# Order of the sixteen denominator matmuls: strip by strip instead of channel block by channel block

### Which function is being tuned?

```python
q = jax.nn.elu(q) + 1.0
k = jax.nn.elu(k) + 1.0
kv = k * v
k_cumsum = jnp.cumsum(k, axis=1)
kv_cumsum = jnp.cumsum(kv, axis=1)
denom = jnp.einsum('bthd,bthd->bth', q, k_cumsum)
denom = jnp.clip(denom, EPS, None)[..., None]
y = q * kv_cumsum / denom
y = y.reshape(Bsz, Tlen, C)
return jnp.einsum('btc,ec->bte', y, Wproj) + bproj
```

### What does the change do?

The two loops of `denominator` are exchanged. The same sixteen matmuls with the same operands, the same start and stop marks and the same semaphore at the end are issued with the token slice `s` outside and the channel block `cc` inside.

```diff
--- before.py
+++ after.py
@@ -908,8 +908,8 @@
                 pe.wait_ge(qk_done, CC * a + CC)
 
                 pe.wait_ge(kv_done, CC * a + CC)
-                for cc in range(CC):
-                    for s in range(TT):
+                for s in range(TT):
+                    for cc in range(CC):
                         last = pe.matmul(M0[s * SEG:s * SEG + SEG, 0:P], head_sum[:, cc, :], qk[:, cc, s * P:s * P + P],
                                          start=(cc == 0), stop=(cc == CC - 1))
                 last.then_inc(den_mm, 1)
```

### What did one profiled run look like?

How to read it: one execution, slowest core, us unless ns; L and a number is a source line. 1 busy time by engine, 2 the same in 40 slices (tenths; PEclk the granted TensorE clock), 3 DMA queues, 4 the chain that set the end, 5 groups by cost and what they waited for, 6 DMA issues and landing times.

```text
span 2427.8 us, 33320 instructions
## 1 busy us (share of the span) xinstructions
PE 2351.3 (97%) x11584; PEld 1953.9 (80%) x11584; DVE 1745.7 (72%) x2721; ACT 1149.6 (47%) x1921; POOL 614.7 (25%) x516
## 2 busy tenths in 40 slices
PE   6769999999999999999999999999999999999997
PEld 5558888888888888888888888888888888888786
DVE  6768777686876869777686876869677686875553
ACT  4334445444554454545444554454545444554543
POOL 2331312312132122312312132122312312132210
PEclk9879999999999999999999999999999999999999
DMA  7333525244353443525244353443525344332331
GB/s 277 118 135 122 178 88 190 101 139 161 105 179 103 146 145 122 196 88 190 100 139 161 105 181 102 149 142 122 195 90 187 102 139 161 105 139 83 109 109 66
DMA packets 83400, 331.85 MB, mean 137 GB/s; under 512 B 11810, under 2 KB 11810, under 8 KB 72738
## 3 DMA queue, kind: packets, MB, share of 16 engines
q1 hardware_dynamic: 83234, 329.72, 39.3%
HBM read 306.61 MB, written 23.07 MB: 136 GB/s over the span
## 4 chain that ended last, share of the span: by engine, by line
PE 94%; DVE 3%; ACT 1%; issue 1%; DMA 1%; POOL 1%; ACTq 0%; POOLq 0%; DVEq 0%; SPq 0%
PE acc L1054 28%; PE h_ps L1038 10%; PE h_ps L1040 9%; PE h_ps L1039 9%; PE m L874 7%; PE m L902 7%; PE m L904 7%; PE m L903 7%; PE m L954 2%; PE m L1010 2%; PE m L1024 1%; PE m L926 1%; PE m L913 1%; PE m L977 1%; PE m L969 1%
## 5 line engine op out<-in xcount | busy, mean ns | idle before, releaser
L775 DVE TENSOR_TENSOR h_lo<-hid,h_hi 128x512 fp32r<-128x512 f32 x256 | 277.0, 1082 | 258.6 <-ACT h_hi L445 258.6
L440 ACT ACTIVATE hid<-h_ps,b 128x512 f32<-128x512 f32 x256 | 176.5, 689 | 585.6 <-PE h_ps L1040 584.9
L1054 PE MATMUL acc<-we_hi,h_hi 128*128 128x512 f32 x1024 | 407.0, 397 | 1.5 <-DVE h_lo L775 1.5
L1038 PE MATMUL h_ps<-x2T_hi,we_hi 128*128 128x512 f32 x1024 | 406.3, 397 | 1.6 <-DVE x2T_lo L761 1.3
L1040 PE MATMUL h_ps<-x2T_hi,we_lo 128*128 128x512 f32 x1024 | 399.4, 390 | 0.0
L1054 PE MATMUL acc<-we_hi,h_lo 128*128 128x512 f32 x1024 | 399.2, 390 | 0.0
L1054 PE MATMUL acc<-we_lo,h_hi 128*128 128x512 f32 x1024 | 399.0, 390 | 0.0
L1039 PE MATMUL h_ps<-x2T_lo,we_hi 128*128 128x512 f32 x1024 | 398.7, 389 | 0.0
L767 DVE TENSOR_TENSOR we_lo<-raw,we_hi 128x1024 fp32r<-128x1024 f32 x256 | 365.2, 1427 | 28.8 <-ACT we_hi L430 28.6
L387 ACT ACTIVATE e_f<-m,sb_qkv,scale 128x512 f32<-128x512 f32 x128 | 99.7, 779 | 537.9 <-PE m L904 537.9
L902 PE MATMUL m<-xT_hi,wq 128*128 128x512 f32 x768 | 304.4, 396 | 16.1 <-DVE wq L557 10.7
(11 more groups left out here) (136 smaller groups left out, 3737.1 us busy)
## 6 DMA issues: line engine op xcount, KB each, us to landing
raw<-in_w SPq DMA_DIRECT2D x256, 512.0 KB, 4.0
wq<-wq_scratch SPq DMA_DIRECT2D x180, 512.0 KB, 3.3
xT_raw<-in_xT SPq DMA_DIRECT2D x16, 1024.0 KB, 6.7
x<-in_x_tok SPq DMA_DIRECT2D x16, 1024.0 KB, 5.5
ctx_T<-in_ctxT SPq DMA_DIRECT2D x16, 1024.0 KB, 8.3
ctx_tok<-in_ctx_tok SPq DMA_DIRECT2D x16, 1024.0 KB, 6.1
out_dram<-x SPq DMA_DIRECT2D x16, 1024.0 KB, 4.8
wq_scratch<-wq SPq DMA_DIRECT2D x12, 512.0 KB, 4.7
```

Source lines behind the costliest of these rows:

```text
L440: act.activation(hid[:, f % 2, :], H_PS[:, :], ACT.Relu, bias=b1[:, b % 2, f:f + 1]).then_inc(h_done, 1)
L775: dve.tensor_tensor(h_lo[:, f % 2, :], hid[:, f % 2, :], h_hi[:, f % 2, :].bitcast(F32), ALU.subtract).then_inc(hlo_done, 1)
L1038: pe.matmul(H_PS[:, :], we_hi[:, g % NW, js], x2T_hi[:, j, :], start=(j == 0), stop=False)
L1054: last = pe.matmul(acc[t][:, :], hx[:, f % 2, ts], wx[:, g % NW, C:], start=(f == 0 and n == 0), stop=(f == FC - 1 and n == 2))
```

### What were the times without the change?

| | |
|---|---|
| median of three runs | 2429.61 us |
| profiled execution, its own time | 2429.61 us |
| its span | 2427.8 us |
| mean granted TensorE clock | 0.986 |
| TensorE matmul busy | 2351.3 us (97%) |
| TensorE weight load busy | 1953.9 us (80%) |
| VectorE busy | 1745.7 us (72%) |
| ScalarE busy | 1149.6 us (47%) |
| GpSimd busy | 614.7 us (25%) |
| chain that ended last, by engine | TensorE 94%, VectorE 3%, ScalarE 1% |

### What happened to the run time?

The kernel now needs 0.82% more time.

The kernel after took 2449.39 us, the median of four runs (2446.51 to 2451.39), against 2429.68 us before: ratio 1.0082, 95% interval 1.0067 to 1.0096, so 16 to 23 us slower. Both profiled executions have a mean granted clock of 0.986.

A forecast was written before the change was run, and what follows sets the result against it. TensorE was taken to bound the kernel where the change acts. Without overlap 2.56 us more a batch, less about 0.3 us for borders, gave 2.26 us, 36 us in sixteen: 2429.6 + 36 = 2466 us, range 2438 to 2472.

The forecast's parts named there:

- Main cause: Denominator matmuls on TensorE: passes to one strip run one behind the other, overlapping only at borders; 36 us more in all.
- Where the kernel is bound: TensorE, around the denominators: no idle time before them in the steady state, so their cost is paid in full, sixteen times.
- The rival of cheap short loads: Denominator passes: 32-column loads, not concurrency, make them cheap; 2430 us, or 2442 if part; within 0.2% had chance 0.12.
- the overlap at the borders between strips: Denominator passes at the three strip borders: overlap takes about 0.3 us a batch off 2.56 us, leaving 2.26 us.
- the other possibility: Denominator strips: their queues run ahead far enough to overlap in the new order too; 2430 us; within 0.2% had chance 0.12.
- Nothing gives it back: Vector work behind the denominators shifts by the same amount as the matmuls that wait for it; no time regained.

### Why the forecast of slower was right and its size too large

The forecast was 36 us more, 2466 us; 19.7 us more were measured, 2449.4 us. "Hold" is here the time from the first denominator pass to the start of the next matmul, and a pass is one of the two recorded instructions of a float32 matmul.

**Main cause: right, and shown.** The old order writes four strips of 32 PSUM partitions in turn, and TensorE works on the four at the same time; the new order writes eight passes to one strip before it goes on, and passes to one strip run one after the other, one every 109 ns. The hold of the denominators rises from 1.01 to 2.39 us a batch. With all matmuls sent to one strip it was 3.61 us in the old order and 3.61 in the new one, and the kernel took 2472.1 and 2473.6 us. So the gap between the orders (1.38 us) exists only where there are several strips to overlap. The Trainium skill, TensorEngine Tiling (Array Packing), section Key Properties, says that different tiles can load weights and multiply in parallel; the traces agree: four passes to four strips start within 20 ns, those to one strip 109 ns apart.

**Where the kernel is bound: right in the main.** The forecast took TensorE for what bounds the kernel, so that the denominators' extra time is paid in full, sixteen times. In the 14 batches in which all stages are full TensorE never waits around the denominators, and the time from one batch's denominators to the next grew by 1.32 us, nearly the whole 1.38. Together they make 18.5 of the 22.0 us between the two profiled spans. The two batches of the filling pipeline left the kernel after only 1.9 us behind; there part of the extra work fell into waits, one of which shrank from 7.4 to 4.3 us. The last 1.5 us were lost to the clock and not in the denominators: in the profiled execution of the kernel after, matmuls of the last batches started 0.43 instead of 0.23 us apart for about 3 us, at the lower clock level. The profiles of all four other kernels that were slower than before show the same loss at the same place, and that of the one that wasn't slower (two channel blocks in a row per strip) doesn't. So the later times may bring it about; that, and whether the executions behind the medians had it, isn't shown.

**The rival of cheap short loads: refuted.** The forecast left open that loads of 32 columns, not concurrency, made the passes cheap (no change, 2430 us, or 2442 us if it were part of it). The kernels that send all matmuls to one strip have the same short loads, and their hold is 3.61 us, about as long as the 3.57 us for which the Gram product's 32 full-width passes hold the chain of waits.

**The term that was mis-sized: the overlap at the borders between strips.** The forecast took 2.56 us more a batch for passes without any overlap, took 0.3 us off for the three borders, about one step of 0.109 us each, and so came to 2.26 us a batch and 36 us in all. The runs show 3.61 - 2.39 = 1.22 us of overlap left in the new order, four times as much; with the measured 1.38 us a batch the same sum gives 22 us. The measured rise was 19.7 us in the medians, 55% of the forecast. The forecast had named the other possibility, that the strips' queues run ahead far enough to overlap in the new order too, as a way to no change at all. It came true in part: they run ahead, but not far enough to hide the change.

In the trace of the new order the passes start singly at 0, 133, 242 and 351 ns, and at 461 and 466 ns for the first time two start together. The best reading is that the next strip starts when the one before has three passes left to start, so that the last three wait in line while TensorE takes on work for another strip, and four of a strip's eight steps are shared at each border: 4 x 8 - 3 x 4 = 20 steps instead of 32, and 20 are seen.

How far this reading holds: a rule of three waiting passes for each strip, with 109 ns a step, was worked out from the starts of six kernels and then forecast a seventh. With three channel blocks in a row per strip and the fourth afterwards it gave 1.74 us of hold, and 1.74 were measured (two waiting would have given 2.07, four 1.41); the time rose by 10.8 us against 12 forecast. An earlier version, three waiting in all strips together, was refuted. For a kernel that writes two strips in turn and then the other two it gave 1.68 us, and for one that writes two channel blocks in a row to each strip and then the other two 1.38; 1.47 and 1.05 were measured. Still inferred is which strip a recorded pass belongs to, since the trace doesn't name it, and why the line holds three is open. The Trainium skill, TensorE: Matmul & The Clock Gate, section The mechanism, calls matmuls strictly first in, first out in start and end. Here the measurement differs. If the two passes of a matmul are issued one behind the other, strict order could share one step at each of the three borders only, 29 steps or over 3.1 us; if all first passes were issued ahead of all second ones, there would be seven borders and 25 steps, over 2.7 us. The new order took 20 steps, and its hold was 2.39 us. The measurement decides.

**Nothing gives it back: right but for 0.8 us.** The forecast said that vector work behind the denominators only shifts with them. The clipping of the denominators on VectorE now waits for TensorE in all 16 batches, 9.7 us in total, 1.1 us before, but no later matmul waits for it while the pipeline is full, so it adds nothing of its own. Of 14 x 1.38 = 19.3 us in the full batches 18.5 are found in the time; the runs don't show what gives back the other 0.8.

### What carries over to other kernels?

When small outputs go to different 32-partition strips of PSUM, issue them so that consecutive matmuls change strip; accumulating one strip to its end first gave up more than half of the overlap here (1.01 against 2.39 us for 16 float32 matmuls of 128x32 by 128x128, with 3.61 us on one strip). It needn't be strict: two accumulation steps per strip in a row held TensorE for 1.05 us and cost the kernel nothing measurable (ratio 1.0004), three 1.74 us and 0.4%, four 2.39 us and 0.8%. Other types and shapes were not tried. Price such a group by the start of the next matmul behind it, not by the duration of its instructions: the median pass was recorded with 273 ns in every one of these kernels, whether the group's hold was 1.01 or 3.61 us.

### What did the runs show of the hardware that was not expected?

TensorE takes on work for another strip past passes that still wait for theirs, and seems to keep a line for each strip: with four passes in a row for each of four strips, the strips start at 0, 13, 26 and 40 ns, while by the order of issue nine passes wait. A strip's first pass is followed by its next after 133 ns, later ones mostly after 109 ns. A float32 pass with a 32-column load on one strip takes nearly the step of one at full width (109 against 112 ns): 32 of them held TensorE for 3.61 us, the Gram product's 32 held the chain for 3.57 us. Going from full width to strips has a price of its own, the same in both orders: the first denominator pass starts 0.32 us after the full-width matmul ahead of it, the first pass of the Gram product 0.23 us.
